# Two message-passing layers over a large node table: sums leave in their own turn, dense relu on ScalarE into PSUM, output rows copied DRAM to DRAM

## The edit

The `AHEAD` and `LAG` constants change. In layer one and two a group's sums, product and total are made in the group's own turn on ACT, PE and DVE (in layer two DVE takes the total one turn later instead of two). SP and not ACT issues the 28 fills of `agg`; ACT issues the loads of the constants. In the dense pass ACT writes relu(agg) into PSUM in three pieces and DVE adds them to x. Only `mid` is stored from SBUF; `out_rows` is copied from `mid` in DRAM, eight chunks later.

```diff
-AHEAD1, AHEAD2 = 13, 5
-LAG = 5
+AHEAD1, AHEAD2 = 10, 7
+LAG = 3
+COPY_LAG = 8
+PIECES = 3
...
+        ps_relu = [[ps_sum[0], ps_out[0], ps_catT], [ps_sum[1], ps_out[1], ps_hid]]
+        piece = CHUNK * D // PIECES
...
# SP
-            sp.wait_ge(masks_ready, 1)
-            sp.dma_start(w_sb[0:D, 0:D], w).then_inc(w_loaded, 16)
...
-            sp.wait_ge(agg_begun, 16 * NC)
+            sp.wait_ge(bias_filled, 1)
+            for c in range(NC):
+                sp.dma_start(agg_v[:, bass.ts(c, CHUNK * D)], bias_rows.rearrange("p r d -> p (r d)")).then_inc(agg_begun, 16)
             sp.dma_start(cat[:, :, 2 * D:], ea).then_inc(ea_loaded, 16)
...
+            sp.wait_ge(agg_begun, 16 * NC)
             sp.wait_ge(spare_stored, 32)
...
+            def mid_landed(c):
+                sp.wait_ge(mid_stored[c % DENSE], 16 * (c // DENSE + 1))
+
+            def copy_out(c):
+                mid_landed(c)
+                sp.dma_start(out_v[:, bass.ts(c, CHUNK * D)], mid_v[:, bass.ts(c, CHUNK * D)]).then_inc(out_stored, 16)
+
             for c in range(NC):
-                s, n = c % DENSE, c // DENSE
                 sp.wait_ge(mid_ready, c + 1)
-                sp.dma_start(mid_v[:, bass.ts(c, CHUNK * D)], node_x[:, s, :]).then_inc(mid_stored[s], 16)
-                sp.dma_start(out_v[:, bass.ts(c, CHUNK * D)], node_x[:, s, :]).then_inc(out_stored[s], 16)
+                sp.dma_start(mid_v[:, bass.ts(c, CHUNK * D)], node_x[:, c % DENSE, :]).then_inc(mid_stored[c % DENSE], 16)
                 if c + DENSE < NC:
                     load_agg(c + DENSE)
                 if 0 <= c - 1 and c - 1 + DENSE < NC:
-                    s, n = (c - 1) % DENSE, (c - 1) // DENSE
-                    sp.wait_ge(mid_stored[s], 16 * (n + 1))
-                    sp.wait_ge(out_stored[s], 16 * (n + 1))
+                    mid_landed(c - 1)
                     load_x(c - 1 + DENSE)
+                if c >= COPY_LAG:
+                    copy_out(c - COPY_LAG)
+            for c in range(NC - COPY_LAG, NC):
+                copy_out(c)
...
# GpSimd, before the adds of layer two
-            for s in range(DENSE):
-                pool.wait_ge(out_stored[s], 16 * len(range(s, NC, DENSE)))
+            pool.wait_ge(out_stored, 16 * NC)
...
# DVE, node_chunk
-                dve.wait_ge(agg_loaded[s], 16 * (n + 1))
-                nc.vector.scalar_tensor_tensor(out=node_x[:, s, :], in0=node_agg[:, s, :], scalar=0.0, in1=node_x[:, s, :],
-                                               op0=ALU.max, op1=ALU.add).then_inc(mid_ready, 1)
+                for k in range(PIECES):
+                    part = node_x[:, s, bass.ts(k, piece)]
+                    dve.wait_ge(relu_ready, PIECES * c + k + 1)
+                    last = nc.vector.tensor_tensor(part, ps_relu[c % 2][k][:, 0:piece], part, ALU.add)
+                last.then_inc(mid_ready, 1)
...
# DVE, layer two
                 centre(two, g, from_dst(g))
+                if g >= 1:
+                    total2(g - 1)
                 wait(dve, two.summed, g - 1)
                 compare(NG + g, g).then_inc(spread_used, 1)
                 variance(two, g)
-                if g >= 2:
-                    total2(g - 2)
                 normal(two, g, from_dst(g))
...
# ACT
-            act.wait_ge(bias_filled, 1)
-            for c in range(NC):
-                act.dma_start(agg_v[:, bass.ts(c, CHUNK * D)], bias_rows.rearrange("p r d -> p (r d)")).then_inc(agg_begun, 16)
             act.wait_ge(masks_ready, 1)
+            act.dma_start(w_sb[0:D, 0:D], w).then_inc(w_loaded, 16)
...
                 root(one, g)
-                if g >= 1:
-                    sums(one, g - 1, D + 1)
-                if g >= 2:
-                    total1(g - 2)
...
+                sums(one, g, D + 1)
+                total1(g)
+
+            def relu_chunk(c):
+                s, n = c % DENSE, c // DENSE
+                act.wait_ge(agg_loaded[s], 16 * (n + 1))
+                wait(act, mid_ready, c - 1)
+                for k in range(PIECES):
+                    nc.scalar.activation(ps_relu[c % 2][k][:, 0:piece], node_agg[:, s, bass.ts(k, piece)], ACT.Relu)\
+                        .then_inc(relu_ready, 1)
 
             for g in range(NG + 1):
                 if g < NG:
                     square(src2, g)
+                    for c in chunks(g):
+                        relu_chunk(c)
...
# ACT, layer two
-                if g >= 1:
-                    sums(two, g - 1, HID)
                 act.wait_ge(hidden, g + 1)
                 nc.scalar.activation(hid[:, :, :].rearrange("p t d -> p (t d)"), ps_hid[:, :], ACT.Relu).then_inc(hid_ready, 1)
-            sums(two, NG - 1, HID)
+                sums(two, g, HID)
...
# PE, layer one
                 node_sums(one, g, g, wh[:, g % 2, :, :], D + 1)
-                if g >= 1:
-                    product(one, g - 1, w_sb[:, :], D + 1, D + 1)
                 spread_dst(g + 2)
-            product(one, NG - 1, w_sb[:, :], D + 1, D + 1)
+                product(one, g, w_sb[:, :], D + 1, D + 1)
...
# PE, layer two
-                if g >= 1:
-                    product(two, g - 1, w2_sb[:, :], HID, D)
                 pe.wait_ge(hid_ready, g + 1)
                 node_sums(two, NG + g, g, hid, HID)
                 if g + 2 < NG:
                     spread_dst(NG + g + 2)
-            product(two, NG - 1, w2_sb[:, :], HID, D)
+                product(two, g, w2_sb[:, :], HID, D)
```

More of the change, by code:

```diff
@@ L150, in gnn_kernel @@
         x_loaded, agg_loaded = sems("x_loaded", DENSE), sems("agg_loaded", DENSE)
-        mid_ready, mid_stored, out_stored = sem("mid_ready"), sems("mid_stored", DENSE), sems("out_stored", DENSE)
+        relu_ready, mid_ready = sem("relu_ready"), sem("mid_ready")
+        mid_stored, out_stored = sems("mid_stored", DENSE), sem("out_stored")
         def wait(eng, s, value):
@@ L164, in from_src, with chunks @@
             return cat[:, tiles(g), D:2 * D]
+        def chunks(g):
+            return range(g * NC // (NG - 1), min(NC, (g + 1) * NC // (NG - 1)))
         block = ctx.enter_context(nc.Block())
@@ L205, in _ @@
                 if 0 <= c - 1 and c - 1 + DENSE < NC:
-                    s, n = (c - 1) % DENSE, (c - 1) // DENSE
-                    sp.wait_ge(mid_stored[s], 16 * (n + 1))
-                    sp.wait_ge(out_stored[s], 16 * (n + 1))
+                    mid_landed(c - 1)
                     load_x(c - 1 + DENSE)
+                if c >= COPY_LAG:
+                    copy_out(c - COPY_LAG)
+            for c in range(NC - COPY_LAG, NC):
+                copy_out(c)
+            sp.wait_ge(spare_stored, 32)
+            sp.wait_ge(out_stored, 16 * NC)
             sp.wait_ge(two.added, 16 * NT)
-            for s in range(DENSE):
-                sp.wait_ge(out_stored[s], 16 * len(range(s, NC, DENSE)))
-                sp.wait_ge(mid_stored[s], 16 * len(range(s, NC, DENSE)))
-            sp.wait_ge(spare_stored, 32)
         @block.gpsimd
@@ L372, in _ @@
                     centre(src2, g, from_src(g))
-                for c in range(g * NC // (NG - 1), min(NC, (g + 1) * NC // (NG - 1))):
+                for c in chunks(g):
                     node_chunk(c)
@@ L395, in _ @@
                 variance(two, g)
-                if g >= 2:
-                    total2(g - 2)
                 normal(two, g, from_dst(g))
-            total2(NG - 2)
             total2(NG - 1)
@@ L404, in _ @@
             act.dma_start(b_sb[:, :], b.partition_broadcast(P)).then_inc(bias_loaded, 16)
-            act.wait_ge(bias_filled, 1)
-            for c in range(NC):
-                act.dma_start(agg_v[:, bass.ts(c, CHUNK * D)], bias_rows.rearrange("p r d -> p (r d)")).then_inc(agg_begun, 16)
             act.wait_ge(masks_ready, 1)
+            act.dma_start(w_sb[0:D, 0:D], w).then_inc(w_loaded, 16)
+            act.dma_start(b2_sb[:, :], b2.partition_broadcast(P)).then_inc(consts_loaded, 16)
+            act.dma_start(w1_sb[:, :], w1).then_inc(consts_loaded, 16)
+            act.dma_start(w2_sb[:, :], w2).then_inc(consts_loaded, 16)
+            for t in range(GT):
+                act.dma_start(b1_sb[:, t, :], b1.rearrange("(a n) -> a n", a=1)).then_inc(consts_loaded, 16)
             def square(layer, g):
@@ L438, in _ @@
                 root(one, g)
-                if g >= 1:
-                    sums(one, g - 1, D + 1)
-                if g >= 2:
-                    total1(g - 2)
-            total1(NG - 2)
-            sums(one, NG - 1, D + 1)
-            total1(NG - 1)
+                sums(one, g, D + 1)
[7 more added lines that the diff above has]
+                        .then_inc(relu_ready, 1)
             for g in range(NG + 1):
```

## The program it belongs to

```python
h = maximum(layernorm(x), 0)
x = x + relu(segment_sum(edge_weight[:, None] * (h @ w)[src], dst) + b)      # layer one
h = maximum(layernorm(x), 0)
t = concatenate([h[dst], h[src], edge_attr], 1)                             # 48 + 48 + 32
x = x + segment_sum(relu(t @ W1 + b1) @ W2 + b2, dst)                       # layer two
```

## Where the time went without the edit

| | |
|---|---|
| median of 3 runs | 1546.87 us |
| profiled execution, its own time | 1544.36 us |
| its span in the trace | 1542.6 us |
| busy share of the span, PE / DVE / ACT / POOL | 55% / 41% / 18% / 78% |
| layer one: first gather, first add, last add issued | 4.45, 71.07, 631.46 us |
| dense stage: first gather of `agg`, landing of `mid`'s last chunk, first add of layer two | 634.74, 902.83, 932.44 us |
| DVE's idle time before the first variance, which begins at 42.70 us | 23.11 us |
| ACT's chain of issuing the fills of `agg` | 5.47 to 40.92 us |
| last of the 52 gathers before the first add begins | 69.82 us |
| DMA rate in 50 to 55, 55 to 60 and 60 to 65 us | 398, 208, 185 GB/s |
| DMA busy share, 650 to 900 us, in steps of 50 us | 0.79, 0.86, 0.87, 0.90, 0.78 |
| granted TensorE clock, 300 to 540 us / 952 to 1500 us | 0.72 / 0.78 |

### One profiled run, no edit

The page is one execution under the profiler, slowest core; times in us unless marked ns, Lnnn a source line. Parts: engine busy times, 40 slices in busy tenths (PEclk is TensorE's granted clock), DMA queues, the critical chain, the costliest instruction groups (busy, mean ns, idle before and its releaser), DMA issues.

```text
span 1542.6 us, 9591 instructions
## 1 busy us (share of the span) xinstructions
PE 855.4 (55%) x2450; PEld 389.9 (25%) x2450; DVE 640.0 (41%) x1967; ACT 281.1 (18%) x884; POOL 1204.1 (78%) x984
## 2 busy tenths in 40 slices
PE   0799554564554654000000029979788887978880
PEld 0233111111111211000000015444444444444440
DVE  2798334343343432154444555333333333333330
ACT  0444122122122211011111112111111111111110
POOL 6778888888888886777777777888888888888875
PEclk9999776776777777555555559887777777777785
DMA  8932222222222222478889831222222222222221
GB/s 349 288 87 16 15 16 16 16 15 16 15 16 15 16 16 12 137 254 307 307 305 345 297 117 15 16 16 17 16 16 16 16 16 16 17 16 16 17 14 9
DMA packets 98342, 125.06 MB, mean 81 GB/s; under 512 B 68699, under 2 KB 78751, under 8 KB 98288
## 3 DMA queue, kind: packets, MB, share of 16 engines
q0 software_dynamic: 75264, 24.15, 18.8%
q1 hardware_dynamic: 18848, 81.01, 14.6%
q10 hardware_dynamic: 4176, 19.29, 3.1%
HBM read 56.75 MB, written 67.63 MB: 81 GB/s over the span
## 4 chain that ended last, share of the span: by engine, by line
POOL 57%; DMA 17%; issue 16%; DVE 4%; ACTq 2%; PE 2%; ACT 1%; POOLq 0%; DVEq 0%
POOL out_rows L251 15%; POOL agg L251 14%; POOL summed_src L230 13%; DMA out_rows<-tot,row 9%; POOL cat L238 8%; DMA agg<-tot,row 8%; POOL cat L222 6%; ACTq L407 2%; DVE same L318 2%; PE ps_sum L478 1%; DVE scratch L337 1%; DMA summed_src<-agg,idx 0%; DVE wh L350 0%; ACT std L416 0%; POOLq L155 0%
## 5 line engine op out<-in xcount | busy, mean ns | idle before, releaser
L478 PE MATMUL ps_sum<-same,wh 128*49 128x512 f32 x392 | 248.5, 793 | 251.2 <-DVE wh L350 251.0
L251 POOL DMA_INDIRECT out_rows<-tot,row x196 | 310.0, 1582 | 71.7 <-issue 58.2
L251 POOL DMA_INDIRECT agg<-tot,row x196 | 307.2, 1568 | 70.1 <-issue 57.9
L322 DVE TENSOR_REDUCE total<-cat 128x4 f32<-128x192 f32 x147 | 51.7, 352 | 596.8 <-DMA cat<-mid,idx 334.8
L318 DVE TENSOR_SCALAR same<-ps_dst,dst_col 128x512 f32<-128x512 f32 x392 | 266.5, 742 | 13.1 <-PE ps_dst L472 13.0
L510 PE MATMUL ps_catT<-ident,cat 128*128 128x128 f32 x196 | 41.6, 349 | 391.4 <-DVE cat L364 391.4
L230 POOL DMA_INDIRECT summed_src<-agg,idx x196 | 206.3, 1053 | 61.2 <-issue 59.5
L222 POOL DMA_INDIRECT cat<-in_x,idx x196 | 190.3, 971 | 64.9 <-issue 48.2
L238 POOL DMA_INDIRECT cat<-mid,idx x196 | 190.0, 970 | 62.5 <-issue 47.2
L478 PE MATMUL ps_sum<-same,hid 128*128 128x512 f32 x392 | 224.1, 724 | 0.7 <-ACT hid L461 0.7
L412 ACT ACTIVATE sq<-xc 128x192 f32<-128x192 f32 x147 | 53.2, 362 | 694.3 <-DVE xc L323 694.1
(11 more groups left out here) (47 smaller groups left out, 636.9 us busy)
## 6 DMA issues: line engine op xcount, KB each, us to landing
agg<-node_x ACTq DMA_DIRECT2D x28, 672.0 KB
node_x<-in_x SPq DMA_DIRECT2D x28, 672.0 KB, 8.0
node_agg<-agg SPq DMA_DIRECT2D x28, 672.0 KB, 6.9
mid<-node_x SPq DMA_DIRECT2D x28, 672.0 KB, 3.1
out_rows<-node_x SPq DMA_DIRECT2D x28, 672.0 KB, 5.6
cat<-in_x,idx POOLq DMA_INDIRECT x196, 2.5
cat<-in_ea SPq DMA_DIRECT2D x1, 3136.0 KB, 18.6
agg<-tot,row POOLq DMA_INDIRECT x196, 3.1
```

The lines of the kernel that those rows point to most:

```text
L251: pool.indirect_dma_start(to, bass.IndirectOffsetOnAxis(ap=row[:, g * GT + t:g * GT + t + 1], axis=0), tot[:, slot, t * D:(t + 1) * D], No ...
L478: last = nc.tensor.matmul(ps_sum[g % 2][0:height, :], left[:, t, :], same[:, k % 2, t, :], start=t == 0, stop=t == GT - 1)
```

## Expected

GpSimd was taken to bound all three stages: -17 (dense-stage stalls) - 8 (waits for landed adds) - 4 (first total of layer two) + 1 (start) = -28, so 1520 us, range 1505 to 1540.

## Timing with the edit

The edit cost 16.3% of the run time.

The kernel takes 1798.49 us (1795.48 to 1800.34) against 1546.72 us for the kernel before on the same chip: a ratio of 1.163, with a 95% interval of 1.161 to 1.165. It is 252 us slower, where 1520 us and a gain of about 28 us had been forecast. PE is TensorE here, PEld its weight loads, DVE is VectorE, ACT ScalarE, POOL GpSimd and SP SyncE.

A forecast was written before the change was run, and what follows sets the result against it.

The forecast's parts named there:

- the danger: Each turn a serial chain through ACT, PE, ACT; in layer one estimated at 12 us against GpSimd's 11.8, hidden by gathers' lead.
- the strongest slower time: Layer one's turn at 13.2 us, PE just as late in layer two, clock near 0.7: about 1560 us; slower 0.07.
- The gain of 3 us net: Layer one: two fewer waits for landed adds, about 2 us each, less a net 1 us at the start.
- where 17 had been forecast: Dense stage: of about 22 us of gather stall beside DVE's relu and add, the new DVE instruction wins back 17 us.
- The lag: Layer edges: LAG from 5 to 3 removes two waits for landed adds of about 2 us per layer, 8 us.
- where 8 had been forecast: Layer two: two waits for landed adds of about 2 us each go, and the 4.2 us wait for the first total.

## Review

### Why the prediction was wrong

**The main cause.** In layer two the change lets DVE take the total of the group before at the start of a turn, ahead of the mask, the variance and the scaling of the next group. All three then stand in DVE's (VectorE's) program behind a wait for the product of the group before on PE (TensorE); in the turn read DVE was idle for 13.78 us there, and made the mask, the variance and the scaling only then. PE's next transposes wait for the scaling: PE and DVE take turns. The step from the first add of one group to that of the next went from 12.40 to 17.93 us, 48 times, which is 265 us. With that one statement moved behind the variance, and nothing else altered, the kernel took 1528.3 us instead of 1798.5.

**How 5.5 us a group came of it.** The larger part of the cost is not the idle time itself but what it did to PE's clock. In the changed kernel PE was idle for 4.3 us a turn before its transposes (1.8 us before the change), and its granted clock in layer two fell to 0.66 of full speed (0.78 before), so that PE's own part of the turn grew as well. With four matmuls of no use put into that hole, and the order of the statements kept, the clock was 0.95, the node sums of the turn read took 3.70 instead of 6.67 us, and the kernel took 1616.1 us in one run. Against the kernel with the statement moved (12.21 us a step), the order at near full clock costs 1.8 us and the lower clock 3.9 us of the 5.7. The clock is no independent cause: with the order mended and no filler it was 0.81.

**The step that failed.** The prediction named the danger, a turn that is one serial chain through ACT, PE and ACT, but costed that chain for layer one alone. For layer two it only assumed that PE would be just as late, and came to 1560 us as the strongest slower time. It never walked layer two's turn through DVE. There the chain has a fourth link, which the diff shows: the call for the total stands ahead of the mask. The trace of the kernel before gave its price, as an estimate: there a mask takes 2.72 us, the variance 0.34, the total 0.36, the scaling 0.36; PE was busy for 466.27 of the 548 us from 952 to 1500 us, which is 10.8 us of a turn of 12.65 us. Put end to end that is 14.6 us, without a single copy of ACT between them, against a mean step of 12.4 us; the change measured 17.93 us. The chance of 0.88 for a gain was given to a sum that had no term for this.

**Layer one held.** There the sums moved into their own turn too, and GpSimd's adds did not wait for them: 0.3 us once. DVE has no wait for the product there; only ACT has, and the lead of the gathers covers it. The layer ended at 634.52 us against 634.74. The gain of 3 us net that was expected there (two fewer waits for landed adds, less a wait at the start) did not come: the waits for landed adds fell from 11.9 to 6.6 us, but fewer gathers stood before the first add, which then waited 6.0 us for the fill of the table.

**The dense stage was right in the main.** A gather issued while DVE ran the fused relu and add of a chunk had taken 1.50 instead of 0.94 us. With relu(agg) in PSUM, so that DVE's add reads one operand from SBUF, the mean of 196 gathers fell from 1053 to 954 ns: 19 us less, where 17 had been forecast. Not all of it showed. GpSimd ends its gathers earlier and then waits longer for the last chunk of `mid`, 7.41 us after the change and 3.04 before:

```profile
903.60 0.94 POOL L238 DMA_INDIRECT cat<-mid,idx  x1 [3.04 <-DMA mid<-node_x]
...
888.43 0.94 POOL L249 DMA_INDIRECT cat<-mid,idx  x1 [7.41 <-DMA mid<-node_x]
```

So the stretch from the first gather of `agg` to the first gather of layer two fell from 268.9 to 253.9 us, 15 us. No run put DVE's old instruction back alone; what speaks for it is the overlap on the timeline and the length of the gathers. The Trainium skill, GPSIMD Engine Reference, section Specifications, states that GpSimd shares its SBUF interfaces with VectorE and contends with DVE instructions that have two SBUF inputs; the trace agrees, with these numbers.

**The lag was half right.** The change lets gathers run out three groups before the end of a layer instead of five; this was to save two waits for landed adds, 4 us, in each layer. In layer two this is not free: with the lead shrinking to 3 groups and totals taken two turns later, the last adds waited 31.4 us for totals, and the kernel took 1549.8 us with all the orders of layer two as before. With totals one turn later, taken behind the variance, they waited 11.1 us. The smaller lag needs the earlier totals; earlier totals with the old lag were not tried.

**The sum, otherwise.** Without the misplaced statement the kernel took 1528.3 us, inside the forecast range of 1505 to 1540 and 8 us above the forecast time. A good part of these 8 us lies in the waits of layer two's adds: 9.3 us for landed adds and 4.2 us for the first total became 11.1 us for late totals at the end, so 2.4 us were won where 8 had been forecast; late totals had no term in the sum. What the copies in DRAM cost or bring was not isolated.

### What to carry to other kernels

When a wait moves in one engine's program, list what stands behind it in that queue and who needs it; then add up the turn once around, through every engine that now hands over to the next, at the lowest clock that the profile shows. An engine that waits for the result of a group should do the work of the next group first. A change that leaves TensorE idle in each turn can cost more than the idle time, as it did here, so compare the granted clock of that stage before the cause is put down to the order alone. And where a wait has several possible causes and the profile names none, compare the end of the wait with the time at which each of them was done.

### What was not expected of the hardware

Idle time of PE had a price beyond its length. In layer two, from 940 to 1500 us, the granted clock was 0.66 with a hole of 138.9 / 32 = 4.3 us a turn before the transposes, 0.81 with 56.2 / 45 = 1.2 us, and 0.95 when matmuls of no use filled the hole down to 32.5 / 39 = 0.8 us; the kernel with 392 more matmul records was 182 us faster. The hole before the transposes does not set the clock alone: with DVE's total two turns later and ACT's square ahead of its sums that hole was gone, PE was idle elsewhere (56.7 us before its products), and the clock was 0.77. The Trainium skill, TensorE: Matmul & The Clock Gate, section What's actually happening, says that a monitor sets the clock from how busy PE has been recently; the first three clocks here agree in direction, and the fourth shows that PE's idle time elsewhere counts too.

DVE's relu and add of 1344 elements took 1.55 us in one instruction with both operands in SBUF, and about 0.6 us for each of three pieces of 448 with one operand in PSUM: longer in sum, and yet the stage was shorter, while the gathers beside it took 0.94 to 1.1 us.
